# Down weights before gate weights on ACT in the experts, and edge counts summed in two PSUM regions by turns

## What was changed

In the attention there are now two count regions, columns 0 to 749 and 1024 to 1773, used by turns. A register `side` on PE and another on DVE hold the column offset. PE waits ahead of a unit only for the add of the unit before the last. The pieces of the projections start at bank 4 and rotate over four banks, where they started at bank 3 and rotated over five. In the experts ACT's two roundings change places, and neither waits for `s_t` itself; the wait for `s_t` behind the two stays.

```diff
--- before.py
+++ after.py
@@ -344,7 +344,7 @@
         PIECES = [("qk", i, j) for i in range(len(SPANS)) for j in range(4)] + [("v", b, 0) for b in range(NB)]
         QK = 4 * len(SPANS)
         GROUPS = [range(0, 8)] + [range(7 + u, 8 + u) for u in range(1, 15)] + [range(0)] * (UC - 15)
-        FIRST, ROT, HL = 3, 5, 4
+        FIRST, ROT, HL, OTHER = 4, 4, 4, 2 * 512
         bank = lambda r: FIRST + r % ROT
 
         with ExitStack() as cx:
@@ -429,10 +429,12 @@
                 pe.wait_ge(s_wqkv, 16)
                 pe.wait_ge(s_std, len(SPANS))
                 pe.wait_ge(s_cent, len(SPANS))
-                for a, w in ((0, 512), (512, CW - 512)):
+                for a, w in ((OTHER, 512), (OTHER + 512, CW - 512)):
                     mm = pe.matmul(c.psf[0:B, a:a + w], c.zero16[0:1, 0:B], c.zero16[0:1, 0:w], start=True, stop=True)
                 mm.then_inc(s_free, full)
                 pe.wait_ge(s_tab, 1)
+                side = pe.alloc_register("peside")
+                pe.reg_mov(side, 0)
                 for u in range(UC):
                     for r in GROUPS[u]:
                         piece(r)
@@ -440,15 +442,17 @@
                     last = len(tiles_of(u)) - 1
                     pe.wait_ge(s_low, u + 1)
                     with pe.Fori(0, number) as k:
-                        pe.wait_ge(s_add, n + k + 2)
+                        at = pe.snap(side, min_val=0, max_val=OTHER)
+                        pe.wait_ge(s_add, n + k + 1)
                         for q in range(last + 1):
                             if q % 2 == 0:
                                 pe.wait_ge(s_row, n * full + k * halves(u) + q // 2 + 1)
                             for a, w in ((0, 512), (512, CW - 512)):
-                                mm = pe.matmul(c.psf[0:B, a:a + w], low1[:, u % 2, q, :], row1[:, q, a:a + w],
+                                mm = pe.matmul(c.psf[0:B, bass.ds(at + a, w)], low1[:, u % 2, q, :], row1[:, q, a:a + w],
                                                start=(q == 0), stop=(q == last))
                             if q % 2:
                                 mm.then_inc(s_free, 1)
+                        pe.reg_mov(side, pe.to_reg(OTHER - at))
                 pe.wait_ge(s_ev, len(PIECES))
                 pe.wait_ge(s_add, n + number + 2)
                 for b in range(NB):
@@ -538,14 +542,17 @@
                 dve.wait_ge(s_zero, 1)
                 prev = dve.alloc_register("prev")
                 dve.reg_mov(prev, 0)
+                side = dve.alloc_register("dveside")
+                dve.reg_mov(side, OTHER)
 
                 def add(done, number):
 
                     dve.wait_ge(s_free, done)
                     dve.wait_ge(s_add, number)
                     first = dve.snap(prev, min_val=0, max_val=N - 1)
+                    part = dve.snap(side, min_val=0, max_val=OTHER)
                     at = table[:, :, bass.ds(first, WC)].rearrange("p g n -> p n g")
-                    dve.tensor_tensor(at, at, c.psf[0:B, 0:CW].rearrange("p (n g) -> p n g", g=SH10), ALU.add)\
+                    dve.tensor_tensor(at, at, c.psf[0:B, bass.ds(part, CW)].rearrange("p (n g) -> p n g", g=SH10), ALU.add)\
                         .then_inc(s_add, 1)
 
                 dve.sem_inc(s_add, 1)
@@ -568,6 +575,7 @@
                         cols = c.rel[:, tiles[0]:tiles[-1] + 1]
                         dve.tensor_scalar(cols, cols, -float(CW), None, ALU.add).then_inc(s_next, 1)
                         add(n * full + k * halves(u) + full, n + k + 1)
+                        dve.reg_mov(side, dve.to_reg(OTHER - dve.snap(side, min_val=0, max_val=OTHER)))
                         dve.reg_mov(prev, dve.to_reg(c.nc.s_assert_within(base + k * WC, 0, N - 1)))
                     if u:
                         for r in GROUPS[u]:
@@ -1205,16 +1213,12 @@
 
                     r, s = e % WR, e % WS
                     act.wait_ge(s_rgu[r], 16 * (e // WR + 1))
-                    if e >= WS:
-                        act.wait_ge(s_t, e)
                     act.activation(wh[:, s, GU], wexp[:, r, GU], ACT.Copy).then_inc(s_ghi, 1)
 
                 def down_weights(e):
 
                     r, s = e % WR, e % WS
                     act.wait_ge(s_rdn[r], 16 * (e // WR + 1))
-                    if e >= WS:
-                        act.wait_ge(s_t, e + 1)
                     act.activation(wh[:, s, DN], wexp[:, r, DN], ACT.Copy).then_inc(s_dhi, 1)
 
                 flat = lambda t, j: t[:, 2 * j:2 * j + 2, :].rearrange("p k n -> p (k n)")
@@ -1230,10 +1234,10 @@
                     pas.total(name)
                 for e in range(NE):
                     q = e % 2
+                    if e + 1 < NE:
+                        down_weights(e + 1)
                     if e + 2 < NE:
                         weights(e + 2)
-                    if e + 1 < NE:
-                        down_weights(e + 1)
                     act.wait_ge(s_t, min(e + 2, NE))
                     if e >= 2:
                         act.wait_ge(s_st[q], pas.sum(f"act{q}", e // 2, e // 2 * 2) * 16)
```

## What the kernel has to compute

```
edge_index = stack([src, dst])
x = x + attention(layernorm(x), edge_index)   # 8 heads of 32, exp(q.k/sqrt(32)) per edge, summed by receiver
x = x + experts(layernorm(x))                 # softmax router, 64 experts, 6 per token, plus 2 shared experts
x = x + message_passing(layernorm(x), edge_index, edge_attr)   # MLP per edge, segment sum, GRU, batch norm
x = x + kan(layernorm(x))                     # spline features, two layers
# one expert, for the tokens routed to it (all float32):
#   out = (silu(t @ w_gate.T) * (t @ w_up.T)) @ w_down.T, times the token's gate, summed by token
```

## The kernel as it stood

| | |
|---|---|
| median of 3 runs | 2389.14 us (2387.55 to 2391.43) |
| profiled execution, its own time | 2376.94 us |
| its span | 2375.2 us |
| PE busy | 2020.1 us (85%) |
| DVE busy | 1337.3 us (56%) |
| ACT busy | 1096.9 us (46%) |
| POOL busy | 681.5 us (29%) |

### Its profile

The page is one execution under the profiler, slowest core; times in us unless marked ns, Lnnn a source line. Parts: engine busy times, 40 slices in busy tenths (PEclk is TensorE's granted clock), DMA queues, the critical chain, the costliest instruction groups (busy, mean ns, idle before and its releaser), DMA issues. The chain is left out here.

```text
span 2375.2 us, 36495 instructions
## 1 busy us (share of the span) xinstructions
PE 2020.1 (85%) x10667; PEld 1501.1 (63%) x10667; DVE 1337.3 (56%) x1905; ACT 1096.9 (46%) x1732; POOL 681.5 (29%) x470
## 2 busy tenths in 40 slices
PE   5776799778949999999967679999999984899998
PEld 2455444255537777777756438999755544898997
DVE  6584377434226666766630425555411228999996
ACT  2462466121026666766630107777301115776674
POOL 3000200000764534544437127778200004000000
PEclk8897899877979999999989899999999998999999
DMA  2200780113037877877736238888400011000001
GB/s 89 78 1 1 202 276 11 38 58 124 2 92 251 282 242 254 294 269 267 270 116 170 86 96 202 205 202 205 167 0 1 0 79 81 1 1 1 0 0 44
DMA packets 118430, 282.55 MB, mean 119 GB/s; under 512 B 51264, under 2 KB 58426, under 8 KB 108542
## 3 DMA queue, kind: packets, MB, share of 16 engines
q1 hardware_dynamic: 50478, 189.25, 23.8%
q0 software_dynamic: 67792, 91.34, 13.7%
HBM read 242.05 MB, written 53.89 MB: 125 GB/s over the span
## 5 line engine op out<-in xcount | busy, mean ns | idle before, releaser
L1951 PE MATMUL ps<-ft,kw 128*128 128x125 f32 x2880 | 343.1, 279 | 37.0 <-DVE ft L1876 23.8
L1951 PEld LDWEIGHTS ps<-ft,kw 128*128 128x128 f32 x2880 | 331.1, 193 | 51.1 <-DVE ft L1876 30.7
L1122 POOL DMA_INDIRECT xg<-nrows,idx x128 | 245.0, 1914 | 264.7 <-PE ps L1148 232.5
L1445 POOL DMA_INDIRECT pg<-prows,srcI x170 | 214.3, 1261 | 55.3 <-issue 39.5
L1476 PEld LDWEIGHTS ps<-ehot,msg 125*128 125x128 f32 x1360 | 159.7, 193 | 11.6 <-issue 5.7
L1210 ACT ACTIVATE wh<-wexp 128x2048 fp32r<-128x2048 f32 x64 | 122.8, 1920 | 95.7 <-DVE gates L1266 62.2
L1476 PE MATMUL ps<-ehot,msg 125*128 125x125 f32 x1360 | 160.6, 277 | 6.6 <-ACT ehot L1568 5.4
L1900 ACT ACTIVATE ksq<-ksrc,kn 128x750 f32<-128x750 f32 (+2 forms) x144 | 116.5, 813 | 97.7 <-DVE cube L1859 97.7
L1820 POOL COPY ksrc<-nT 128x500 f32<-128x500 f32 (+1 forms) x10 | 10.8, 1075 | 520.9 <-SPq L1811 281.1
L1161 PE MATMUL ps<-wh,xh 128*128 128x512 f32 x364 | 151.0, 415 | 6.6 <-DVE xl L1285 6.6
L1272 DVE TENSOR_TENSOR wgl<-wexp,wh 128x2048 fp32r<-128x2048 f32 x64 | 146.6, 2291 | 2.2 <-ACT wh L1210 2.0
(11 more groups left out here) (276 smaller groups left out, 4072.3 us busy)
## 6 DMA issues: line engine op xcount, KB each, us to landing
wexp<-wexp_d SPq DMA_DIRECT2D x64, 1024.0 KB, 6.2
wexp<-wexp_d SPq DMA_DIRECT2D x64, 512.0 KB, 6.3
yrows<-y SPq DMA_DIRECT2D x91, 256.0 KB, 5.8
yrows<-nought POOLq DMA_DIRECT2D x1, 16384.0 KB, 57.1
attr<-attr_d SPq DMA_DIRECT2D x42, 250.0 KB, 5.5
kw<-kw_d SPq DMA_DIRECT2D x2, 4608.0 KB, 19.0
qs<-qk SPq DMA_DIRECT2D x32, 156.2 KB, 7.0
ks<-qk SPq DMA_DIRECT2D x32, 156.2 KB, 7.1
```

Source lines behind the costliest of these rows:

```text
L1122: pool.indirect_dma_start(xg[:, e % 2, h, :], None, d["nrows"], bass.IndirectOffsetOnAxis(ap=idx[:, 2 * e + h:2 * e + h + 1], axis=0), bou ...
L1445: pool.indirect_dma_start(pg[:, p % 4, t % 2, :], None, d["prows"], bass.IndirectOffsetOnAxis(ap=c.srcI[:, t:t + 1], axis=0)).then_inc(s_g ...
L1951: mm = pe.matmul(out[:, m * B:m * B + B], w[:, k, f, m * P:m * P + P], ft[:, f % RF, a:a + B], start=False, stop=False, skip_group_check=True)
```

## Expected

Counting was taken as bound by PE's wait for the add and then DVE's register chain, the experts by the wait of `he`. 26 + 16 = 42 off 2389.14 gives 2347; own range 2336 to 2356, stated range 2335 to 2366.

## On the chip

New time over old: 0.9826, so faster.

The changed kernel takes 2347.43 us (median of 6 runs, 2344.59 to 2353.27), the kernel before on the same chip 2388.43 (2386.92 to 2393.45). The ratio is 0.9826, interval 0.9811 to 0.9841: 41.0 us less, against 42 forecast. A second measurement gives 0.9816 (0.9803 to 0.983).

What follows compares the result with a forecast made beforehand.

Steps and rivals of the forecast that it cites:

- B: Counting: with a second count region, DVE's register chain from add to next rows sets units of 5.85; 16 us off.
- The added registers: Counting: one or two register steps more per unit, on DVE in the chain, 0.1 to 0.2 us per unit.
- Rival 1: Counting: the register chain is no floor, units about 4.95, B gives 34 us, time 2329; chance 0.08.
- Rival 3: Counting: register addresses in PSUM hold PE up as much as the wait did, only A left, 2363; chance 0.09.
- The rotation over four banks: Projection pieces beside the counting: four banks instead of five cost nothing, as each bank was left four units ago.
- A: Experts: earlier down rounding removes the wait of `he`, 0.53 in each of 61, 32 us; 26 after the gather.
- the gather's limit: Experts: in one-pass streaks the token gather becomes late next, cutting A's gain from 32 to 26 us.
- Rival 2: Experts: POOL is shut out by back-to-back subtractions, A gives 12 us, time 2361; chance 0.17.
- the third case: Experts: DVE keeps the lock at the gap between two subtractions; the same as Rival 2.
- Rival 4: Experts: gather latency grows over 13.3 us from the turning; at 14 the kernel is slower, 2400; chance 0.03.
- the prediction's own recurrence: Experts: each turning is the later of previous plus a cycle and turning two before plus its gather; gave 26 us.

Runs made afterwards that it cites:

- B alone: The kernel before with only the counting edit, two count regions by turns: 2382.56 us, ratio 0.9938, against 2398.76 before.
- the two load experiments: The changed kernel with one table read less per unit on DVE: 2349.29 us, ratio 0.9794; with one read more: 2370.21 us, ratio 0.9873.

## Review

### Why the prediction was right, point by point

**The chain of registers (B).** Right, and it is what set the size. A unit takes 5.93 (forecast 5.85), alike in the stretches with a granted clock of 0.93 and 0.83, and the stage ends at 210.0 (forecast 208.4), so B is 13.9 in the stage where I took 16; B alone by its runs gives 15 (2398.76 times 0.0062). The added registers were mis-sized a little: I took 0.1 to 0.2, and the arithmetic on `side` alone is 0.221. Rival 1, 34 us, is refuted by the two load experiments. Rival 3 is refuted by PE's waits. The rotation over four banks cost nothing that can be seen.

**The wait of `he` (A).** The mechanism was right, and 26 was close: 25.4 in the changed kernel's trace, 29.2 in its second one. But two terms of it were wrong and cancelled, so that the sum came out this close is luck.

The first: without the gather I took 32, 0.53 for each first pass. With three buffers in both kernels, so that the gather holds up neither, the experts take 503.1 and 462.7: 40.4 less, 0.66 for each of 61. The idle time of 0.57 in the waits was too little. The printed end of a matmul is modelled and lies behind the start of the next one: the one from 723.06 above ends at 723.46, and the turning starts at 723.28. So idle time after a printed end is only a part of what the wait costs. The rows had the right measure, start to start. These are the last down matmul and the turning of `he` in the expert of the earlier trace rows, then in the last expert but one, both before the change:

```profile
740.04 0.39 PE L1173 MATMUL ps<-wdl,hh 128*128 x1
740.98 0.44 PE L1191 MATMUL ps<-ident,he 128*128 128x128 f32 x2 [0.55 <-DVE he L1303]
1205.68 0.39 PE L1173 MATMUL ps<-wdl,hh 128*128 x1
1205.94 0.44 PE L1191 MATMUL ps<-ident,he 128*128 128x128 f32 x2
```

They are 0.94 apart in the first and 0.26 in the second, and 0.22 in the changed kernel above. Summed over the 91 passes this distance falls from 65.4 to 26.1 us. The last expert but one already showed the short distance; I had read only its missing idle time.

The second: I took 6 us for the gather's limit; it is 11 to 15 (40.4 less 25.4 or 29.2). POOL did get through between the two subtractions and ended earlier, as the earlier trace rows had shown: over the 59 gathers from the sixth on POOL's two parts ended 4.60 after the turning, where it had been 5.06. But the data landed 5.82 after that, where it had been 5.35 (by the last landing record that the trace kept of each gather; some are missing). The sum stayed at 10.42 against 10.41, so the earlier end on POOL brought no earlier token. It does so in every trace: 10.41 to 10.45 with the old order, 10.23 to 10.44 with an earlier down rounding, also at a DMA share of 0.82 with three buffers. The first of POOL's two parts ends at the same distance in all of them, 3.1 to 3.3; whether that sets the landing is not shown. PE's wait for tokens rose from 3.7 to 14.8 us, which the prediction had put at 5 to 15. An estimate: with 0.66 a pass and gathers exactly as long as before, the prediction's own recurrence on the trace of before gives 28 us, which lies between the two traces.

Rival 2 (POOL shut out by both subtractions, which the prediction also calls the third case) is refuted by the rows of POOL: its first part ends at 743.55, while the second subtraction runs to 743.81. The rule of the Trainium skill ("SBUF — State Buffer", Who interferes with whom) sets an exclusive lock between a DVE instruction with two SBUF inputs, as each of the subtractions is, and a GpSimd instruction that reads SBUF. The rows agree with it for POOL: the part that begins beside the first subtraction takes 2.36, and the next one, behind both, 1.00. They don't show the other direction, since the second subtraction takes 1.22 as without POOL beside it. Rival 4 (a slower kernel by longer gathers) counts a gather from the turning; by that its mean did not grow (10.42 against 10.41, where 13.3 would decide), though the landings behind POOL's end came 0.47 later.

**The sum.** 26 + 16 forecast, 25.4 + 13.9 in the stages of the traces, 41.0 in the medians. The spans of the two profiles alone would have shown 24.8, because the message stage of the shown trace of before was 17 to 30 us shorter than in all other traces; the stages have to be compared one by one.

### What to carry to other kernels

A wait names only what came last. Before a wait is removed, follow the engine's own sequencer through the same stretch: if its register work ends just ahead of the released instruction (0.05 us here), suspect it as the next floor, and test it with one register read more or less. Measure what a pipelined engine loses from start to start, against a place in the same trace without the wait, and not by printed idle time. When a loop gets shorter, look at once for the request that is issued one turn ahead; give it another turn if memory allows.

### What the runs showed of the hardware that was not expected

- Table reads into registers decide a stage of matmuls: one read a unit, 0.30 plus 0.18 of arithmetic, moved it by 9 us down or 14 us up over 22 units.
- The second of two indirect gathers left POOL 0.46 earlier, and the tokens landed no earlier: 10.42 after the turning, against 10.41.
- A stage with the same code and data took 269 us in one execution and 286 to 300 in twelve others.
